# Attention in a fused kernel: the products with V of two blocks stand together

**Profiler page.** How to read it: one execution, slowest core, us unless ns; L and a number is a source line. 1 busy time by engine, 2 the same in 40 slices (tenths; PEclk the granted TensorE clock), 3 DMA queues, 4 the chain that set the end, 5 groups by cost and what they waited for, 6 DMA issues and landing times. The chain is left out here.

```text
span 1192.9 us, 23767 instructions
## 1 busy us (share of the span) xinstructions
PE 1092.7 (92%) x8040; PEld 534.6 (45%) x8048; DVE 877.6 (74%) x2004; ACT 780.2 (65%) x1691; POOL 322.1 (27%) x379
## 2 busy tenths in 40 slices
PE   5999999999999999999999999999898862799994
PEld 2123333333333333333333333333666652799993
DVE  4879878888987987997888898870467663355555
ACT  2158777777777777777787787787567431355553
POOL 4131041022104104103101310034225556244450
PEclk7589999999999999999999999999898875799997
DMA  5609107405602800820640460000600011222227
GB/s 130 113 14 190 34 2 163 73 8 108 129 2 71 145 21 15 179 44 1 142 95 2 95 124 1 1 20 1 175 11 30 30 35 52 56 71 71 68 60 288
DMA packets 66204, 85.53 MB, mean 72 GB/s; under 512 B 15544, under 2 KB 48952, under 8 KB 64552
## 3 DMA queue, kind: packets, MB, share of 16 engines
q1 hardware_dynamic: 60744, 72.91, 28.3%
q0 software_dynamic: 4320, 8.89, 2.2%
q10 hardware_dynamic: 1024, 2.23, 0.6%
HBM read 57.08 MB, written 26.65 MB: 70 GB/s over the span
## 5 line engine op out<-in xcount | busy, mean ns | idle before, releaser
L733 DVE TENSOR_REDUCE neg_half<-slot 128x1 f32<-128x512 f32 x1024 | 634.5, 684 | 106.1 <-PE slot L508 86.9
L647 ACT ACTIVATE probs<-ring 128x512 f32<-128x512 f32 x1024 | 528.7, 603 | 138.8 <-PE ring L517 136.4
L517 PE MATMUL ring<-stack_q,stack_k 50*128 50x512 bf16 (+1 forms) x2048 | 421.3, 384 | 1.9
L559 PE MATMUL acc<-probs,v_sb 128*32 128x512 f32 x2048 | 275.4, 610 | 0.0
L517 PEld LDWEIGHTS ring<-stack_q,stack_k 50*128 50x128 bf16 (+1 forms) x2048 | 152.7, 93 | 259.1 <-issue 111.8
L510 PE MATMUL slot<-twin_k,twin_q 48*128 48x512 bf16 x512 | 183.1, 393 | 20.4 <-DMA twin_q<-parts_dram 12.2
L508 PE MATMUL slot<-stack_k,stack_q 48*128 48x512 bf16 x512 | 163.3, 394 | 2.8 <-DVE neg_half L733 2.8
L1573 ACT ACTIVATE zt<-bank,b_of 128x128 f32<-128x128 f32 x284 | 81.0, 368 | 86.9 <-PE bank L1541 64.0
L423 POOL CAST m_parts<-neg_max 128x16 bf16<-128x16 f32 x32 | 6.3, 196 | 384.0 <-DVE neg_max L739 384.0
L1516 POOL DMA_INDIRECT rows_tok<-zt,x_in x71 | 68.0, 957 | 89.3 <-DVE zt L1601 86.6
L510 PEld LDWEIGHTS slot<-twin_k,twin_q 48*128 48x128 bf16 x512 | 47.6, 94 | 95.5 <-DVE neg_half L733 72.4
(11 more groups left out here) (161 smaller groups left out, 1133.8 us busy)
## 6 DMA issues: line engine op xcount, KB each, us to landing
parts_dram<-parts SPq DMA_DIRECT2D x30, 384.0 KB, 5.6
stack_k<-parts_dram SPq DMA_DIRECT2D x16, 384.0 KB, 6.3
stack_q<-parts_dram SPq DMA_DIRECT2D x32, 192.0 KB, 7.5
x_in<-rows_in SPq DMA_DIRECT2D x71, 64.5 KB
xp<-in_x SPq DMA_DIRECT2D x8, 512.0 KB, 4.8
stack_k<-parts_dram SPq DMA_DIRECT2D x16, 256.0 KB, 3.9
xr<-in_x SPq DMA_DIRECT2D x8, 512.0 KB, 4.3
out<-zt SPq DMA_DIRECT2D x16, 256.0 KB, 2.1
```

The source lines that it names most:

```text
L517: return pe.matmul(out[:, :], stack_k[s % STACK_BUFS][rows, h, kt * P:(kt + 1) * P], stack_q[s % STACK_BUFS][rows, half, h, :], start=star ...
L559: mm = pe.matmul(acc[32 * h:32 * h + 32, :], v_sb[s // G % 2][:, kt, s % G * HG + h, :], probs[:, j % PROBS, h, :], start=(kt == 0), stop= ...
L647: act.activation(probs[:, j % PROBS, h, :], ring[n % S_BANKS][:, :], ACT.Exp).then_inc(s_empty[n % S_BANKS], 1)
L733: dve.tensor_reduce(neg_half[q % 2][:, half, k:k + 1], slot[n % M_BANKS][:, :], AX.X, ALU.max, negate=True).then_inc(m_empty[n % M_BANKS], 1)
```

**Timings so far.**

- median of three runs: 1188.32 us (1186.17 to 1190.03)
- the profiled execution: 1194.85 us, span 1192.9 us
- PE busy over the span: 1092.7 us, 92%
- DVE busy: 877.6 us, 74%
- ACT busy: 780.2 us, 65%
- POOL (GpSimd) busy: 322.1 us, 27%

**Task.**

```python
tokens = x.reshape(B, C, N).transpose(0, 2, 1)
qkv = (tokens @ w_proj + b_proj).reshape(B, N, NUM_HEADS, 3 * HEAD_DIM)
q, k, v = jnp.split(qkv, 3, axis=-1)
attn = jnp.einsum('bihd,bjhd->bijh', q, k) * SCALE
attn = jax.nn.softmax(attn, axis=2)
res = jnp.einsum('bijh,bjhd->bihd', attn, v).reshape(B, N, NUM_HEADS * HEAD_DIM)
out = res @ w_out + b_out + tokens
```

**Patch.** The job `pv` of block t has the number 10t + 22 where t is even, and 10t + 12 where it is odd, so both products of an even block and the odd one behind it stand behind the next even block. The order becomes: block 0, 1, 2, products 0 and 1, block 3, 4, products 2 and 3, block 5, 6, and so on. Nothing else differs: the numbers of banks, of slots and of `probs` buffers stay.

```diff
     for t in range(STEPS * BLOCKS):
         maxima = min(2, 2 * UNITS * QB - m)
         put(10 * t, "block", (t // BLOCKS, t % BLOCKS, m, maxima))
-        put(10 * t + 12, "pv", (t // BLOCKS, t % BLOCKS))
+
+        put(10 * (t - t % 2) + 22, "pv", (t // BLOCKS, t % BLOCKS))
         m += maxima
```

**Outcome.** Slower: a run takes 5.8% more time than it did.

The changed kernel takes 1256.14 us (median of 8 runs, 1255.28 to 1263.02), the kernel before, beside it, 1189.21 us: a ratio of 1.0576, with a 95% interval of 1.0554 to 1.0599.

A forecast was written before the change was run, and what follows sets the result against it. The four ring banks, and the three slots likewise, were taken to bound each pair: 128 pairs lose 83 to 109 us, less 19 for side jobs, leaving 64 to 90 us more; forecast 1262 us, between 1222 and 1290.

The forecast's parts named there:

- The chain of a pair through the ring: Plain pair, four ring banks: 0.95 us to first exponential, 2.09 for four, 0.66 rounds, 0.10 passage, 1.9 products; 5.7 against 5.05.
- The slots: Three slots to VectorE: eight maxima take 5.06 us, VectorE runs dry behind the double product; a pair up to 5.9.
- A pair was to lose 0.65 to 0.85 us: Loss per pair of blocks in the attention from waits for ring and slots; 128 pairs lose 83 to 109 us.
- Side jobs between a pair's blocks: In about 48 pairs a side job falls partly into the wait: some 0.4 us each taken off, 19 us.
- The passages saved: One scores-to-products passage and back saved per pair: 0.24 us, 31 in all, about 1157 us if the ring isn't the limit.
- VectorE was said to take most of that gain in plain blocks: In plain blocks VectorE's maxima, 2.53 us for four, set the pace and would take most of the saved passages.

**Why the prediction was right, and where it was off.**

The forecast was 1262 us (1222 to 1290), slower with a chance of 0.88; 1256.14 us was measured. The main cause is the one that it named: two blocks of scores stand together, and there are not enough PSUM buffers between TensorE and its two readers, four ring banks for the scores (read by ScalarE) and three slots for the maxima (read by VectorE). TensorE waits for buffers in the second block, and then lets ScalarE and VectorE run dry in the double product. The number that shows it: with exponentials and maxima both cut to a quarter of their columns the changed kernel takes 1134.09 us, 18 us less than the kernel before with the same cuts (1152.47 us); with both whole it takes 67 us more. The waits (with some 7 us from TensorE's clock, see below) thus cost the change about 85 us more than they cost the kernel before, and eat its own gain of 18. No run had more banks or slots. That the readers are not too slow in themselves shows in a plain pair (two blocks without side jobs): of its 5.78 us VectorE's eight maxima fill 4.88 and ScalarE's eight exponentials 4.22.

- **The chain of a pair through the ring was forecast at 5.7 us against 5.05 before.** With the maxima alone cut, so that only the ring is left, a plain pair measured 5.68 us, and its terms came out singly too: 0.95 us to the first exponential, 2.11 for four of them, 0.77 for the last rounds and the passage, 1.85 for the two products.
- **The slots were to raise that to at most 5.9 us.** The pair measures 5.78 us, and with the exponentials alone cut still 5.77 us. Eight maxima were put at 5.06 us, four fifths of a row of ten; where VectorE runs without a wait they take 4.88. The two chains lie 0.1 us apart, so cutting one brings little: 1228.60 us with the maxima cut, 1244.91 us with the exponentials cut, 28 and 11 us less than the changed kernel. Cutting both brings 122 us, three times the sum.
- **A pair was to lose 0.65 to 0.85 us.** A plain pair loses 0.74 us (5.78 less 2 x 2.52).
- **Side jobs between a pair's blocks were to take back 0.4 us each in 48 pairs, 19 us.** This term was too small. The timeline of the changed kernel shows such a pair with an output product (L628 and its partner) between its two blocks of scores:

```profile
507.08 0.39 PE L518 MATMUL ring<-stack_q,stack_k 50*128 50x512 bf16 x1
...
508.68 0.49 PE L628 MATMUL ring<-w_o,o_n 128*128 128x128 f32 x2
...
509.77 0.39 PE L518 MATMUL ring<-stack_q,stack_k 50*128 50x512 bf16 x1
...
511.30 1.92 PE L560 MATMUL acc<-probs,v_sb 128*32 128x512 f32 x16
```

  The side job holds TensorE for 1.09 us (508.68 to 509.77), yet the way from the first round to the double product is 4.22 us (507.08 to 511.30) against 3.92 in a plain pair: about 0.8 us of it falls into the wait. The starts of the products in both traces give the whole sum. There are 127 stretches from one double product to the next. In 44 of them TensorE has a side job between the two blocks, and together these take 2.0 us longer than the same work before. Of the 83 others, 79 take 57.0 us longer, 0.72 each, and four take 9.5 us longer. So a side job took back 0.68 us, 30 us in all: 127 x 0.72, less 30, and 7 more for the four, make the 68.5 us by which the 127 stretches grew. Some 4 us go off again at the start, as the stretches begin at 61.6 us in the changed kernel and at 65.7 us, with the second product, in the kernel before; that leaves about the 65 us by which the end of the products moved.
- **The sum had no term for TensorE's clock.** It went by rows at full clock. In the four long stretches, and nowhere else in the changed kernel between 100 and 890 us, the clock fell to its lower level, 1.2 GHz, for part of the time (windows over their double products; the third number from the right is the granted clock):

```profile
core 0: us, PE busy (x) PEld busy (x) DVE busy (x) ACT busy (x) POOL busy (x), PEclk, DMA share, GB/s
411.70:415.10 3.40, 3.40 (x21) 0.78 (x21) 1.40 (x5) 0.76 (x2) 0.00 (x0) 0.56 0.40 53
623.50:626.80 3.30, 3.30 (x21) 0.76 (x21) 1.38 (x5) 0.76 (x2) 0.00 (x0) 0.57 0.37 48
868.70:872.20 3.50, 3.50 (x17) 0.59 (x16) 0.00 (x0) 1.37 (x3) 3.50 (x6) 0.52 0.02 5
876.50:880.10 3.60, 3.60 (x21) 1.01 (x20) 0.00 (x0) 0.92 (x2) 0.00 (x0) 0.67 0.00 0
```

  A matmul of the product took up to 1.06 us there; the median over the program is 0.59. The 7 us that the four stretches lost beyond 0.72 each are the price, a tenth of the whole loss.
- **The passages saved (from scores to products and back, once a pair) were put at 0.24 us a pair, 31 us in all, if nothing else were to hold the kernel.** With both cuts the change saves 0.15 us a pair (4.67 against 2 x 2.41) and 18 us. The 0.14 us for the way back came out: 1.85 us for two products together, 2.00 for two apart. The 0.1 us for the way there did not. It is spent in the kernel before, where with both cuts the last round before a product takes 0.31 us (187.58 to 187.89) and the one ahead of it 0.22. But in the changed kernel with both cuts the last round before the double product takes longer, 0.37 us (188.46 to 188.83) in one such pair and 0.40 in the median of 18 plain pairs, and twelve rounds up to the product take 2.82 us in either order. What holds it there is open. The Trainium skill, page "TensorEngine Tiling (Array Packing)", section Key Properties, says that a change of tiling mode drains TensorE. The trace agrees in so far as both ways take time here, 0.1 us and 0.15; the data type changes with the mode (bf16 to float32), and no run separates the two.
- **VectorE was said to take most of that gain in plain blocks.** The wait for it is there: the kernel before runs a plain block in 2.52 us, and in 2.41 us with both cuts, so 0.11 us of wait stands in each block. Whether it would have taken the gain is not shown, as the ring and the slots left none.

That a product comes one block later is not the harm: the kernel before with every product one block later, but none beside another, takes 1188.84 us, 0.9986 of the kernel before (0.9968 to 1.0004).

**What to carry to other kernels.**

Before work of one kind is gathered into longer stretches on the busiest engine, count the buffers to its readers: a stretch that makes more results than there are buffers waits for the readers in its course, and a stretch that makes none must be shorter than the readers need to empty them. Here a plain pair saved 0.15 us of passages and paid 0.89 us in waits, a loss of 0.74. Where two readers hold the engine for nearly the same time, test both waits together, since taking away one shows little of what they cost: 28 and 11 us here, where both together gave 122. The Trainium skill, page "Perfetto Trace Analysis", section Identifying Performance Opportunities, reads a gap that repeats on the engine that should be saturated as a possible lack of SBUF or PSUM buffers. The waits of up to 0.4 us for bank and slot in the timeline of a pair here agree.

**What the hardware showed that was not expected.**

Taking away one of two passages from row groups (the scores) to column groups (the products) saved nothing, though the passage takes 0.1 us in the kernel before; taking away one on the way back saved 0.15 us: two float32 products of four column groups take 1.00 us each up to the next scores, and 1.85 us when they stand together.

The mean granted clock of 0.99 over the attention hides four short falls to 1.2 GHz (at about 411, 623, 869 and 876 us; the windows over them show 0.52 to 0.67). Ahead of the first two TensorE had waited more than its average of 767.75 us busy in 797: from 405.00 to 411.70 us it was busy for 5.74 of 6.70 us, from 617.00 to 623.50 for 5.54 of 6.50. But from 511.70 to 518.30 it was busy for 5.63 of 6.60 us, and the clock stayed at 1.00 there and in the double product behind it. The kernel before, busy for 720.64 of 730 us, shows 1.00 throughout, and so do both kernels with both cuts (100 to 700 us: 597.80 and 598.14 us busy of 600). That the waits brought the clock down is likely by these rows, but not shown.
